# Another sequence of the same operations in an eight-core transformer-layer kernel

## What was changed

No operation and no wait is added or taken away. The lists of GpSimd, ScalarE, TensorE and VectorE are in another order (that of SyncE stays), and the fillers stand at other steps in other numbers: 88 instead of 109 in all. The two blocks for ScalarE are left out of the diff here.

```diff
@@ -53,38 +53,38 @@
 
 ORDER = {
     "sync": """x_load.0 x_load.1 shift0.0 shift1.0 shift2.0 shift0.1 shift1.1 shift2.1 store.0 store.1""",
-    "gpsimd": """ln1_rstd.0 ln1_rstd.1 xb.0 tot1.0 xb.1 tot2.0 tot4.0 tot8.0 tot1.1 tot16.0 tot2.1 tot32.0 tot4.1 tot8.1 tot16.1 tot32.1
-ln2_rstd.0 x1b.0 ln2_rstd.1 ln3_rstd.0 x1b.1 rot_q.0 rest_q.0 x2b.0 ln3_rstd.1 lo_q.0 rot_q.1 rest_q.1 lo_q.1 shift0.0
-shift1.0 x2b.1 shift2.0 shift0.1 shift1.1 ln4_rstd.0 shift2.1 x3b.0 x3b.1 ln4_rstd.1""",
...
-    "tensor": """ln1_T.0 vo.0 q.0 zg.0 zk.0 v.0 ln1_T.1 lev0.0 lev1.0 lev2.0 zk.1 zg.1 q.1 lev4.0 lev8.0 v.1 lev0.1 lev16.0 lev32.0 lev64.0
-lev1.1 lev128.0 y.0 lev2.1 ln2_T.0 lev4.1 f1_routed.0 lev8.1 lev16.1 lev32.1 lev64.1 f1_base.0 lev128.1 y.1 f1_ghT.0
-f1_out.0 ln2_T.1 f1_routed.1 ln3_T.0 bq.0 bqs.0 bk.0 f1_base.1 f1_ghT.1 bks.0 f1_out.1 bv.0 ln3_T.1 stack0.0 bq.1 bqs.1 bk.1
-bks.1 stack1.0 max0.0 bv.1 max1.0 stack2.0 max2.0 max3.0 stack3.0 max4.0 max5.0 stack0.1 max6.0 shift0.0 max7.0 stack1.1
-max8.0 max9.0 stack2.1 max10.0 shift1.0 max11.0 stack3.1 max12.0 score0.0 max13.0 score1.0 score2.0 max14.0 score3.0 max15.0
-score4.0 max0.1 score5.0 av0.0 shift2.0 score6.0 max1.1 score7.0 max2.1 max3.1 av1.0 max4.1 score8.0 max5.1 score9.0
-score10.0 max6.1 score11.0 strips0.0 max7.1 score12.0 score13.0 av2.0 score14.0 shift0.1 max8.1 score15.0 max9.1 av3.0
-score0.1 max10.1 strips1.0 score1.1 score2.1 max11.1 oT.0 score3.1 max12.1 score4.1 wo.0 shift1.1 score5.1 max13.1 score6.1
-max14.1 av0.1 score7.1 max15.1 score8.1 score9.1 av1.1 shift2.1 ln4_T.0 score10.1 score11.1 f2_routed.0 av2.1 score12.1
-score13.1 score14.1 score15.1 strips0.1 av3.1 strips1.1 oT.1 wo.1 f2_ghT.0 f2_base.0 f2_out.0 ln4_T.1 f2_routed.1 f2_ghT.1
-f2_base.1 f2_out.1""",
-    "vector": """ln1_stats.0 ln1_norm.0 ln1_stats.1 ln1_norm.1 g.0 k.0 qm.0 scale1.0 diag.0 keep1.0 scale2.0 v_out.0 scale4.0 keep2.0
-scale8.0 k.1 g.1 scale16.0 keep4.0 qm.1 scale32.0 keep8.0 scale64.0 att.0 diag.1 scale1.1 v_out.1 x1.0 ln2_stats.0 scale2.1
-scale4.1 ln2_norm.0 keep1.1 scale8.1 keep2.1 keep4.1 scale16.1 f1_max.0 scale32.1 keep8.1 f1_rank.0 scale64.1 att.1
-f1_weigh.0 f1_gh.0 x1.1 ln2_stats.1 x2.0 ln2_norm.1 ln3_stats.0 f1_max.1 ln3_norm.0 f1_rank.1 f1_weigh.1 f1_gh.1 rope_q.0
-rope_k.0 rot_k.0 x2.1 ln3_stats.1 rest_k.0 ln3_norm.1 bv_out.0 lo_k.0 rope_q.1 rope_k.1 max0.0 rot_k.1 max1.0 rest_k.1
-max2.0 max3.0 lo_k.1 max4.0 bv_out.1 max5.0 clear.0 max6.0 max7.0 max8.0 max9.0 max10.0 max11.0 max12.0 max13.0 max14.0
-max15.0 max0.1 max1.1 max2.1 max3.1 max4.1 max5.1 max6.1 max7.1 norm0.0 max8.1 max9.1 norm1.0 max10.1 max11.1 max12.1 x3.0
-ln4_stats.0 max13.1 max14.1 ln4_norm.0 max15.1 norm0.1 f2_max.0 f2_rank.0 norm1.1 f2_weigh.0 f2_gh.0 x3.1 ln4_stats.1
-ln4_norm.1 x4.0 f2_max.1 f2_rank.1 f2_weigh.1 f2_gh.1 x4.1""",
+    "gpsimd": """ln1_rstd.0 xb.0 ln1_rstd.1 tot1.0 tot2.0 tot4.0 tot8.0 tot16.0 tot32.0 tot1.1 tot2.1 tot4.1 tot8.1 tot16.1 x1b.0
+ln2_rstd.0 tot32.1 xb.1 x1b.1 ln2_rstd.1 ln3_rstd.0 rot_q.0 rest_q.0 lo_q.0 ln3_rstd.1 rot_q.1 rest_q.1 lo_q.1 shift0.0
+shift1.0 x2b.0 x2b.1 shift2.0 shift0.1 shift1.1 shift2.1 ln4_rstd.0 x3b.0 x3b.1 ln4_rstd.1""",
...
+    "tensor": """ln1_T.0 vo.0 zg.0 zk.0 q.0 v.0 ln1_T.1 lev0.0 lev1.0 q.1 zg.1 lev2.0 lev4.0 lev8.0 zk.1 lev16.0 lev32.0 lev64.0 lev128.0
+y.0 lev0.1 v.1 lev1.1 lev2.1 ln2_T.0 lev4.1 f1_routed.0 lev8.1 f1_base.0 lev16.1 lev32.1 lev64.1 lev128.1 y.1 f1_ghT.0
+f1_out.0 ln2_T.1 f1_routed.1 ln3_T.0 bq.0 bqs.0 bks.0 bk.0 f1_ghT.1 f1_base.1 f1_out.1 bv.0 stack0.0 ln3_T.1 bq.1 bqs.1
+bk.1 max0.0 max1.0 stack1.0 bks.1 max2.0 max3.0 bv.1 stack2.0 max4.0 max5.0 stack3.0 shift0.0 max6.0 max7.0 stack0.1
+max8.0 stack1.1 max9.0 max10.0 stack2.1 max11.0 max12.0 stack3.1 max13.0 shift1.0 max14.0 score0.0 score1.0 score2.0
+max15.0 score3.0 max0.1 max1.1 score4.0 shift2.0 score5.0 max2.1 max3.1 score6.0 score7.0 av0.0 max4.1 max5.1 score8.0
+score9.0 score10.0 av1.0 max6.1 score11.0 score12.0 max7.1 strips0.0 score13.0 max8.1 max9.1 score14.0 score15.0
+shift0.1 av2.0 max10.1 max11.1 av3.0 score0.1 score1.1 max12.1 strips1.0 score2.1 max13.1 max14.1 score3.1 score4.1 oT.0
+shift1.1 wo.0 score5.1 score6.1 max15.1 av0.1 score7.1 score8.1 score9.1 shift2.1 av1.1 score10.1 ln4_T.0 score11.1
+score12.1 f2_routed.0 score13.1 score14.1 score15.1 av2.1 strips0.1 av3.1 strips1.1 oT.1 wo.1 f2_ghT.0 ln4_T.1
+f2_routed.1 f2_base.0 f2_out.0 f2_base.1 f2_ghT.1 f2_out.1""",
+    "vector": """ln1_stats.0 ln1_norm.0 ln1_stats.1 ln1_norm.1 g.0 k.0 v_out.0 qm.0 scale1.0 diag.0 scale2.0 keep1.0 scale4.0 keep2.0
+scale8.0 keep4.0 scale16.0 g.1 scale32.0 keep8.0 scale64.0 att.0 k.1 qm.1 scale1.1 x1.0 ln2_stats.0 scale2.1 diag.1
+scale4.1 ln2_norm.0 scale8.1 keep1.1 v_out.1 keep2.1 scale16.1 keep4.1 scale32.1 f1_max.0 keep8.1 scale64.1 f1_rank.0
+att.1 f1_weigh.0 x1.1 f1_gh.0 ln2_stats.1 ln2_norm.1 x2.0 ln3_stats.0 f1_max.1 ln3_norm.0 f1_rank.1 f1_weigh.1 f1_gh.1
+rope_q.0 rope_k.0 rot_k.0 x2.1 rest_k.0 ln3_stats.1 lo_k.0 ln3_norm.1 bv_out.0 rope_q.1 max0.0 max1.0 rope_k.1 max2.0
+max3.0 rot_k.1 max4.0 max5.0 rest_k.1 lo_k.1 max6.0 max7.0 max8.0 max9.0 max10.0 bv_out.1 clear.0 max11.0 max12.0
+max13.0 max14.0 max15.0 max0.1 max1.1 max2.1 max3.1 max4.1 max5.1 max6.1 max7.1 norm0.0 max8.1 max9.1 max10.1 max11.1
+max12.1 norm1.0 max13.1 max14.1 x3.0 max15.1 ln4_stats.0 ln4_norm.0 f2_max.0 norm0.1 f2_rank.0 norm1.1 f2_weigh.0
+f2_gh.0 x3.1 ln4_stats.1 ln4_norm.1 f2_max.1 f2_rank.1 f2_weigh.1 f2_gh.1 x4.0 x4.1""",
 }
 SCHEDULE = {engine: [(word[:-2], int(word[-1])) for word in words.split()] for engine, words in ORDER.items()}
 
@@ -92,9 +92,9 @@
 
 WARM_COLUMNS = 256
 WARM = {
-    "start": (20, 0), "ln1_T": (8, 2), "lev0": (1, 0), "ln2_T": (14, 3), "lev4": (0, 2), "lev128": (0, 5), "f1_out": (4,
-    1), "f1_routed": (0, 6), "ln3_T": (2, 5), "oT": (0, 1), "wo": (0, 6), "ln4_T": (0, 1), "f2_routed": (0, 6), "f2_ghT":
-    (0, 15), "f2_out": (0, 1), "lev2": (0, 4), "lev32": (0, 1), "lev16": (0, 1),
+    "start": (26, 0), "lev0": (0, 6), "lev128": (2, 0), "ln2_T": (5, 1), "f1_routed": (1, 3), "f1_ghT": (8, 0), "ln3_T":
+    (1, 0), "bq": (6, 3), "bk": (1, 0), "stack0": (1, 0), "oT": (0, 5), "wo": (0, 1), "ln4_T": (0, 10), "f2_ghT": (0,
+    4), "f2_out": (0, 4),
 }
```

More of the change, by code:

```diff
@@ L55 @@
     "sync": """x_load.0 x_load.1 shift0.0 shift1.0 shift2.0 shift0.1 shift1.1 shift2.1 store.0 store.1""",
-    "gpsimd": """ln1_rstd.0 ln1_rstd.1 xb.0 tot1.0 xb.1 tot2.0 tot4.0 tot8.0 tot1.1 tot16.0 tot2.1 tot32.0 tot4.1 tot8.1 tot16.1 tot32.1
-ln2_rstd.0 x1b.0 ln2_rstd.1 ln3_rstd.0 x1b.1 rot_q.0 rest_q.0 x2b.0 ln3_rstd.1 lo_q.0 rot_q.1 rest_q.1 lo_q.1 shift0.0
-shift1.0 x2b.1 shift2.0 shift0.1 shift1.1 ln4_rstd.0 shift2.1 x3b.0 x3b.1 ln4_rstd.1""",
-    "scalar": """ln1_norm.0 ln1_xT.0 vo_out.0 ln1_norm.1 q_out.0 tg.0 tk.0 scale1.0 ln1_xT.1 scale2.0 scale4.0 tk.1 tg.1 scale8.0 q_out.1
@@ L60 @@
[L60 to L64, removed]
@@ L65 @@
-score2.1 score3.1 shift1.1 score4.1 score5.1 score6.1 take0.1 score7.1 ln4_norm.0 score8.1 score9.1 take1.1 shift2.1
-ln4_xT.0 score10.1 score11.1 take2.1 score12.1 score13.1 score14.1 score15.1 f2_exp.0 take3.1 oT_out.1 f2_ghT_out.0
-ln4_norm.1 ln4_xT.1 f2_exp.1 f2_ghT_out.1""",
-    "tensor": """ln1_T.0 vo.0 q.0 zg.0 zk.0 v.0 ln1_T.1 lev0.0 lev1.0 lev2.0 zk.1 zg.1 q.1 lev4.0 lev8.0 v.1 lev0.1 lev16.0 lev32.0 lev64.0
-lev1.1 lev128.0 y.0 lev2.1 ln2_T.0 lev4.1 f1_routed.0 lev8.1 lev16.1 lev32.1 lev64.1 f1_base.0 lev128.1 y.1 f1_ghT.0
@@ new lines @@
+shift1.0 x2b.0 x2b.1 shift2.0 shift0.1 shift1.1 shift2.1 ln4_rstd.0 x3b.0 x3b.1 ln4_rstd.1""",
+    "scalar": """ln1_norm.0 ln1_xT.0 vo_out.0 tg.0 tk.0 ln1_norm.1 q_out.0 ln1_xT.1 scale1.0 scale2.0 scale4.0 tg.1 scale8.0 scale16.0
+scale32.0 tk.1 scale64.0 q_out.1 att.0 scale1.1 scale2.1 scale4.1 ln2_norm.0 scale8.1 ln2_xT.0 scale16.1 scale32.1
+f1_exp.0 scale64.1 att.1 f1_ghT_out.0 ln2_norm.1 ln2_xT.1 f1_exp.1 ln3_norm.0 ln3_xT.0 f1_ghT_out.1 hi_q.0 hi_k.0
+mid_q.0 mid_k.0 ln3_norm.1 ln3_xT.1 stack0.0 hi_q.1 stack1.0 mid_q.1 stack2.0 hi_k.1 stack3.0 mid_k.1 stack0.1 shift0.0
@@ new lines @@
+stack1.1 stack2.1 stack3.1 shift1.0 score0.0 score1.0 score2.0 score3.0 score4.0 shift2.0 score5.0 score6.0 score7.0
+take0.0 score8.0 score9.0 take1.0 score10.0 score11.0 score12.0 score13.0 score14.0 shift0.1 score15.0 take2.0 take3.0
+score0.1 score1.1 score2.1 score3.1 oT_out.0 shift1.1 score4.1 score5.1 score6.1 take0.1 score7.1 score8.1 shift2.1
+ln4_norm.0 score9.1 score10.1 ln4_xT.0 score11.1 score12.1 take1.1 score13.1 score14.1 score15.1 take2.1 f2_exp.0
+take3.1 oT_out.1 ln4_norm.1 f2_ghT_out.0 ln4_xT.1 f2_exp.1 f2_ghT_out.1""",
+    "tensor": """ln1_T.0 vo.0 zg.0 zk.0 q.0 v.0 ln1_T.1 lev0.0 lev1.0 q.1 zg.1 lev2.0 lev4.0 lev8.0 zk.1 lev16.0 lev32.0 lev64.0 lev128.0
```

## The computation

```python
x = L0_attn_a_hidden_state                       # 16 x 256 x 128
x = x + attn_a(layernorm(x))    # state = state * g + k (x) v;  o = q . state;  o @ Wo + bo
x = x + ffn(layernorm(x))       # x @ W.T + b + sum over the top 2 of 8 experts of gate * (x A_e.T) B_e.T
x = x + attn_b(layernorm(x))    # 16 heads of 8, rope, softmax(q k.T / sqrt(8)) v, @ Wo.T + bo
x = x + ffn(layernorm(x))
return x
```

## The kernel as it stood

| | before |
|---|---|
| median of 3 runs | 105.41 us (105.41 to 105.57) |
| the profiled execution | 105.25 us |
| its span on the slowest core | 103.5 us (cores 101.1 to 103.5) |
| TensorE matmuls busy | 85.5 us (83%), 735 matmuls |
| VectorE busy | 65.3 us (63%) |
| ScalarE busy | 53.8 us (52%) |
| GpSimd busy | 23.6 us (23%) |
| chain that ended last | TensorE 48%, VectorE 18%, GpSimd 6%, ScalarE 6%, issue 6% |

### Profiler output for the unedited kernel

One profiled execution on the slowest core, in us unless ns is written; L12 is line 12 of the kernel. 1 busy time (PEld: TensorE's weight loads), 2 busy tenths in 40 slices (PEclk: granted clock), 3 DMA queues, 4 the chain that ended last, 5 costly groups with the idle time before them and its releaser, 6 DMA issues.

```text
span 103.5 us, 2049 instructions; the slowest of 8 cores (101.1 to 103.5 us)
## 1 busy us (share of the span) xinstructions
PE 85.5 (83%) x735; PEld 58.1 (56%) x735; DVE 65.3 (63%) x201; ACT 53.8 (52%) x127; POOL 23.6 (23%) x59
## 2 busy tenths in 40 slices
PE   5989999969976964999999987896998876587760
PEld 4768797948753843776666633343463333365540
DVE  0165899889886995077795595785299103673630
ACT  3228485164234144427958698496479857123110
POOL 1025826240034174023404002010022400022000
PEclk9999999999999998599999999999999999999997
DMA  1928999100000000000000000000000000000101
GB/s 22 219 64 166 259 289 310 65 0 0 6 3 0 0 0 0 0 0 0 6 0 3 3 0 3 10 0 3 0 0 2 6 2 0 0 0 20 37 0 51
DMA packets 1906, 4.01 MB, mean 39 GB/s; under 512 B 168, under 2 KB 1384, under 8 KB 1640
## 3 DMA queue, kind: packets, MB, share of 16 engines
q1 hardware_dynamic: 1608, 3.35, 11.7%
q10 hardware_dynamic: 288, 0.53, 2.3%
HBM read 3.58 MB, written 0.26 MB: 37 GB/s over the span
## 4 chain that ended last, share of the span: by engine, by line
PE 48%; DVE 18%; POOL 6%; issue 6%; ACT 6%; POOLq 1%; DVEq 0%
PE gen L802 9%; PE p_o L891 6%; PE p_max L826 5%; DVE neg_max L1183 5%; ACT prob L530 3%; PE p_o L802 3%; DVE ln_xn L963 3%; POOL ln_rstd L344 3%; POOL tot L376 2%; PE p_score L558 2%; PE p_max L598 2%; PE p_turn L905 2%; DVE x L974 2%; PE p_turn L849 2%; PE p_score L872 1%
## 5 line engine op out<-in xcount | busy, mean ns | idle before, releaser
L1183 DVE TENSOR_REDUCE neg_max<-p_max 128x2 f32<-128x512 f32 x32 | 20.7, 686 | 7.7 <-PE p_max L826 7.6
L530 ACT ACTIVATE prob<-p_score 128x512 f32<-128x512 f32 x22 | 12.1, 594 | 0.0
L826 PE MATMUL p_max<-k_stack,q_stack 64*128 64x256 bf16 x64 | 9.8, 273 | 1.3 <-DVE neg_max L1183 1.1
L344 POOL TENSOR_TENSOR ln_rstd<-ln_v,minus_half 128x2 f32<-128x2 f32 x8 | 6.2, 774 | 19.5 <-DVE ln_v L952 19.4
L891 PE MATMUL p_o<-prob,v_ones 128*9 128x256 f32 x128 | 8.4, 379 | 2.1 <-ACT prob L530 1.9
L471 ACT ACTIVATE gated<-gated 128x256 f32<-128x256 f32 x14 | 5.9, 422 | 4.2 <-DVE gated L1033 2.9
L511 ACT ACTIVATE q_stack<-gen 128x512 bf16<-128x512 f32 x8 | 4.8, 595 | 5.6 <-PE gen L802 5.4
L558 PE MATMUL gen<-zeros 128*128 128x256 bf16 x31 | 6.5, 390 | 1.1 <-DVE zeros L932 1.1
L872 PE MATMUL p_score<-q_stack,k_stack 64*128 64x256 bf16 x44 | 6.8, 272 | 0.5 <-ACT prob L530 0.5
L449 ACT ACTIVATE ln_xn<-ln_xc,ln_rstd 128x128 f32<-128x128 f32 x8 | 3.2, 400 | 7.4 <-POOL ln_rstd L344 7.2
L558 PE MATMUL p_score<-zeros 128*128 128x256 bf16 x46 | 6.8, 273 | 0.0
(11 more groups left out here) (229 smaller groups left out, 206.0 us busy)
## 6 DMA issues: line engine op xcount, KB each, us to landing
select<-in_select SPq DMA_DIRECT2D x1, 1536.0 KB, 12.4
late<-in_late SPq DMA_DIRECT2D x1, 1062.5 KB, 8.4
early<-in_early ACTq DMA_DIRECT2D x1, 257.5 KB, 4.0
x_in<-in_x SPq DMA_DIRECT2D x2, 128.0 KB, 4.8
values<-in_values ACTq DMA_DIRECT2D x1, 256.0 KB, 5.4
out<-x SPq DMA_DIRECT2D x2, 128.0 KB, 1.9
masks<-in_masks SPq DMA_DIRECT2D x1, 128.0 KB, 2.0
q_stack<-shift_rows SPq DMA_DIRECT2D x4, 4.0 KB
```

The lines of the kernel that those rows point to most:

```text
L344: pool.tensor_tensor(m["rstd"][:, :], m["v"][:, :], minus_half[:, :], ALU.pow).then_inc(s["rstd_done"].sem, 1)
L530: act.activation(prob[:, n % BATCH, :, :], p_score[head % 3][:, 0, :].rearrange("p (a t) -> p a t", a=2), ACT.Exp, scale=float(HD) ** -0.5 ...
L826: mm = pe.matmul(p_max[use % 2][:, 0, a * T:(a + 1) * T], q_stack[c][rows, p, a * P:(a + 1) * P], k_stack[c][rows, p, :], start=True, stop ...
L1183: dve.tensor_reduce(neg_max[:, at.c, :, half, n // 2], p_max[use % 2][:, 0, :].rearrange("p (a s) -> p a s", a=TILES), X, ALU.max, negate= ...
```

## Timing with the edit

Run time went down by 5.8%.

| | before | after |
|---|---|---|
| median | 105.41 us (105.16 to 105.57, 4 runs) | 99.03 us (98.88 to 100.02, 4 runs) |
| the profiled execution | 105.25 us | 100.02 us |
| its slowest span | 103.5 us (cores 101.1 to 103.5) | 98.2 us (cores 96.0 to 98.2) |
| TensorE / VectorE / ScalarE busy | 85.5 / 65.3 / 53.8 us | 81.7 / 64.2 / 53.6 us |

The ratio of the times is 0.9417, with a 95% interval of 0.9337 to 0.9497: 6.4 us less. ScalarE and VectorE do the same work in nearly the same time as before, so the gain lies in waits. TensorE is busy 3.8 us less, of which the 21 fillers that went, at 0.11 us each, are 2.3 us.

What follows compares the result with a forecast made beforehand. The prediction took TensorE to hold the kernel from 36.6 us on, running dry at 37.8 us. Gains of 0.9 + 0.6 + 1.0 = 2.5 us off 105.41 gave 102.9 us, range 100.9 to 105.3.

Steps and rivals of the forecast that it cites:

- the wait at the weighted values: Attention tail: stream 0's ln4 statistics go behind max15.1, bringing forward score12.1, where ScalarE waits 1.25 us; about 1.0 us gained.
- Stacking moved into the hole: TensorE's 2.36 us wait for stream 1's third norm: 1.3 us of stacking moves in, less 0.4 us for ln3_rstd.1; 0.9 us.
- The clock, 0.6 us: At stack0.0: with the hole halved TensorE's clock may stay up; half of the 1.2 us excess counted, 0.6 us.
- The other side: Fewer fillers at ln2_T and f2_ghT: another hole opens, the clock falls, 1.2 us or more each, 106.5 us; slower 0.21.

## Looking back

### Why the prediction had the direction right and the size wrong

The prediction was 102.9 us, with a range from 100.9 to 105.3, from three gains of 0.9, 0.6 and 1.0 us; the time was 99.03 us. The main cause of the outcome is one that it did not have: the order of row maxima, scores and avs on TensorE, together with the takes on ScalarE. On cores at full clock it shortens the stretch from the first exponential to the last take from 28.7 to 24.7 us, 4.0 of the 6.4 us. With this new order behind the old front the stretch took 24.7 us; with the old order behind the new front 28.7 us. Of the rest 1.1 us lie ahead of that stretch, and 1.3 us are that the slowest core stands less far above an undisturbed one.

**The step that failed: the wait at the weighted values, read as one, and as the last shift's.** The prediction took one wait of 1.25 us ahead of a take near the end of the attention and expected 1.0 us there, from moving stream 0's last statistics on VectorE behind the last row maximum. That wait is the av itself, which stands right behind the exponential that it needs (chain of core 4 before; the take follows at 84.63 us):

```profile
82.78 0.60 ACT prob L530
83.38 0.14 issue
83.52 1.05 PE p_o L891 x16
```

An earlier last maximum moves these rows as a whole, but doesn't shorten the wait. The same 1.25 us stood ahead of three takes of the kernel before, and in that stretch ScalarE was idle for 7.0 of 28.7 us. What moves those takes is in ScalarE's and TensorE's lists; the prediction spoke only of the statistics. Those by themselves measured about 0.6 us: with only them put back ahead of the last maximum (not of the two before it), the changed kernel took 99.67 us and the stretch 25.3 us.

**The gain belongs to no single move.** Two takes and avs placed later on the kernel before gave 0.3% (104.95 us), as the exponentials then waited 1.13 us for scores standing behind maxima. The takes and avs put back on the changed kernel gave 106.67 us, with 29.6 us from the first exponential to the last take on a core at full clock. The maxima put back with the takes left as changed gave 108.43 us; up to the 28th of 32 exponentials, still at full clock, that kernel took 24.6 us, where the changed one took 19.8 and the one before 22.9. Neither half alone gains more than 0.3% on the kernel before. TensorE has one queue, and all three steps go through it: an av waits for ScalarE, a maximum for VectorE, and whichever waits holds the others and starves the engine that would have fed it. The new order puts the maxima mostly in pairs ahead of an av, so that VectorE has two to reduce while the av runs, and six of the eight avs, instead of four, at least two scores behind the last exponential that they need. The other two still make a take wait (1.17 and 0.86 us).

In the Trainium skill, "PSUM — Partial Sum Buffer", section "Engine vs sequencer instructions", ScalarE's, VectorE's and GpSimd's queues are strictly first in, first out, and matmuls start and complete in program order. The traces agree: with the takes back, VectorE waited 1.57 us for a maximum that stood behind an av on TensorE.

**Stacking moved into the hole, 0.9 us: nothing alone.** With stack0.0 ahead of ln3_T.1 and the old fillers left, undisturbed cores took 101.2 us, as before. The stack was held until its last input came (lo_q.0 at 38.34 us), five fillers, 0.55 us in all, came to stand on the chain behind it, and the evacuation of the transposes, 0.39 us, was no longer hidden. The prediction subtracted only the later ln3_rstd.1. The whole change has no fillers between the stack and those transposes, and the residual that the third norm of stream 1 waits for comes 0.4 us earlier (35.81 us against 36.19 on core 7). There the projection behind them (bq.1) is done 1.0 us earlier (40.64 us against 41.68), and the first exponential comes 1.1 us earlier with two more maxima done. So the term came out at about its size, but only together with moves that the prediction did not count.

**The clock, 0.6 us: the mechanism was right, the size half.** With nothing but 20 more fillers in the hole of the kernel before, the time fell by 1.2 us (ratio 0.9882), and no core's clock fell there any more; nor did it in the changed kernel's profiled execution. Six stacking matmuls had taken 1.24 us at the fallen clock and 0.65 at the full one. The prediction read one core; the time is that of the slowest of eight, and the same hole of 2.36 us dropped the clock on four of them. The Trainium skill, "TensorE: Matmul & The Clock Gate", section "What's actually happening", has the clock at one of two rates, 1.2 or 2.4 GHz, and a monitor that runs free of the kernel's start. The rows fit both: the matmuls differ by a factor of 1.9, and cores with the same hole fell or did not. That the moment of the hole decides which core falls is not shown here.

**The other side.** The case for slower was that fewer fillers would open new holes at ln2_T and f2_ghT. (It counted 5 instead of 17 fillers at ln2_T; the table has 6 instead of 17.) One opened elsewhere: in the profiled execution core 6 waited 1.98 us after its start fillers, its clock fell to a mean of 0.66 from 7 to 12 us, and the first residual of stream 0 came 1.6 us later than on core 7 (14.1 against 12.5 us behind its first statistics). It ended at 98.2 us. Core 4, which waited 2.51 us at the same place without a fall and had its input 0.5 us later, ended at 97.9, so in this execution (100.02 us) the fall cost about 0.3 us. Whether a core fell there in the other three, 98.88 to 99.14 us, no trace shows. With the new front and the old order behind it two cores fell in the same stretch, and took 103.3 and 102.4 us against 99.8 to 100.5 on the others.

### What to carry to other kernels

Where one in-order engine serves several others, list the waits of every consumer in a stage before pricing a new order: the same short wait several times over, at an engine with 7 us of idle time in 29, is worth more than any single row shows. Move the producers of one queue together; one step moved alone renames the wait. On eight cores, price a clock fall by the slowest core, and read the granted clock of all of them before taking one as typical.

### What was not expected of the hardware

One hole of the same length, 2.35 to 2.37 us on all eight cores, dropped TensorE's clock on four of them and not on the other four, and made the spans 102.9 to 103.5 us against 101.1 to 101.8. In the changed kernel a hole of 1.98 us ahead of the first transposes dropped it on core 6, and one of 2.51 us at the same place did not on core 4.
